# Spreading gathered rows in DRAM so that three transfers bring a chunk's operands

### Which function is being tuned?

```python
e = jnp.stack([tbl_0[ids[:, 0]], ..., tbl_38[ids[:, 38]]], axis=1)   # (2048, 39, 16)
x0 = h = e; outs = []
for W in (W0, W1):                       # 128 outputs each
    Wr = W[:, :, 0].reshape(Hout, 39, Hk)
    h = jnp.einsum('bfd,bqd,hfq->bhd', x0, h, Wr)
    outs.append(h)
z = jnp.sum(jnp.concatenate(outs, axis=1), axis=2)      # (2048, 256)
h = jnp.concatenate([z, dense_ctx], axis=1)
h = jnp.maximum(h @ W_top1 + b_top1, 0.0)
h = jnp.maximum(h @ W_top2 + b_top2, 0.0)
y = h @ W_top3
```

### Which lines change?

After a tile's rows are in `xq`, two transfers from DRAM to DRAM write them again with every row repeated as the operands need it: `xl` (126 rows of 8 KB per tile) and `xr` (168 rows). The two left operands of a chunk are then one transfer, and the four right ones are two; tile 0 still reads `xq`. The X blocks of two chunks are loaded together, after both are in `X1`, by eight transfers for the pair, and `XB` has three places instead of two. The rows of the next tile are written in the tile's first two chunks (before: in its second to fourth), spread in the third, and waited for in the fourth.

```diff
+LF = F + SHIFT[1]
+RF = 2
+RROWS = QROWS - RF
-NR = 2 * NRT
-NXB = 2
+NXB = 3
...
-        LEFT = sb("LEFT", [P, 2, 2, COLS])
-        R = sb("R", [P, NR, COLS])
+        LEFT = sb("LEFT", [P, 2, len(SHIFT), COLS])
+        R = sb("R", [P, 2, NRT, COLS])
...
+        def loads(u):
+            n = u // 2 + 1
+            return 16 * (n + min(n, CPT // 2))
...
+        def x1_place(u):
+            return int(u % NXB > (u ^ 1) % NXB)
...
+            def spread_rows(t):
+                first = xq[t, 0:LF, :]
+                turns = bass.AP(tensor=first.tensor, offset=first.offset, ap=[[P * D, LF], [P * D, ROT], [1, P * D]])
+                sp.dma_start(xl[t, :, :], turns).then_inc(xlr_written, 16)
+                sp.dma_start(xr[t, :, :], xq[t, RF:QROWS, :].unsqueeze(1).broadcast_to((RROWS, ROT, P * D))
+                             ).then_inc(xlr_written, 16)
+
-            def load_left(u, s):
+            def load_left(u):
                 t, c = u // CPT, u % CPT * COLS
-                at_least(sp, left_copied[s], u - 1)
-                if s == 0:
-                    at_least(sp, x1_filled, u - 1)
-                first = xq[t, SHIFT[s]:SHIFT[s] + F, c:c + COLS]
-                turns = bass.AP(tensor=first.tensor, offset=first.offset, ap=[[P * D, F], [P * D, ROT], [1, COLS]])
-                sp.dma_start(LEFT[0:FULL, s, u % 2, :],
-                             turns).then_inc(left_loaded[s][u % 2], 16)
...
+                for s in range(len(SHIFT)):
+                    at_least(sp, left_copied[s], u - 1)
+                at_least(sp, x1_filled, u - 1)
...
+                else:
+                    first = xl[t, 0:FULL, c:c + COLS]
+                    both = bass.AP(tensor=first.tensor, offset=first.offset,
+                                   ap=[[P * D, FULL], [ROT * (SHIFT[1] - SHIFT[0]) * P * D, len(SHIFT)], [1, COLS]])
+                    sp.dma_start(LEFT[0:FULL, u % 2, :, :], both).then_inc(left_loaded[u % 2], 16)
+
-            def load_right(u, k):
-                n = NRT * u + k
-                at_least(sp, z_done, J * (u - 2) + LAST_USE[k])
-                sp.dma_start(R[0:FULL, n % NR, :],
-                             xq[t, OFF[k]:OFF[k] + F, c:c + COLS].unsqueeze(1).broadcast_to((F, ROT, COLS))
-                             ).then_inc(right_loaded[n % NR], 16)
+            def load_right(u, h):
                 t, c = u // CPT, u % CPT * COLS
+                k = 2 * h
+                at_least(sp, z_done, J * (u - 2) + max(LAST_USE[k:k + 2]))
...
+                else:
+                    row = ROT * (OFF[k] - RF)
+                    first = xr[t, row:row + FULL, c:c + COLS]
+                    both = bass.AP(tensor=first.tensor, offset=first.offset,
+                                   ap=[[P * D, FULL], [ROT * (OFF[k + 1] - OFF[k]) * P * D, 2], [1, COLS]])
+                    sp.dma_start(R[0:FULL, u % 2, k:k + 2, :], both).then_inc(right_loaded[h][u % 2], 16)
-            def load_blocks(u):
-                sp.wait_ge(x1_low, u + 1)
-                at_least(sp, g_filled, NG * (u - NXB + 1))
+            def load_blocks(p):
+                sp.wait_ge(x1_low, 2 * p + 2)
+                at_least(sp, g_filled, NG * (2 * p - 1))
+                places = sorted((2 * p % NXB, (2 * p + 1) % NXB))
+                two = slice(places[0], places[1] + 1, places[1] - places[0])
                 for e in range(NB):
-                    sp.dma_start(XB[D * e:D * e + D, u % NXB, e, :, :, :].rearrange("p g s f -> p (g s f)").bitcast(F32),
-                                 X1[D * e:D * e + D, u % 2, :, :, :].rearrange("p g s f -> p (g s f)").bitcast(F32)
-                                 ).then_inc(xb_loaded[u % NXB], 16)
+                    sp.dma_start(XB[D * e:D * e + D, two, e, :, :, :].rearrange("p u g s f -> p u (g s f)").bitcast(F32),
+                                 X1[D * e:D * e + D, :, :, :, :].rearrange("p u g s f -> p u (g s f)").bitcast(F32)
+                                 ).then_inc(xb_loaded[p % 2], 16)
...
             for u in range(NU):
                 t, c = u // CPT, u % CPT
-                load_left(u, 0)
-                if u == 0:
...
-                else:
-                    load_left(u, 1)
-                    load_right(u, 3)
-                    if u >= 2:
-                        load_blocks(u - 2)
-                    load_right(u, 0)
-                    load_right(u, 1)
-                    load_right(u, 2)
+                load_left(u)
+                load_right(u, 0)
+                if u % 2 == 0 and u >= 2:
+                    load_blocks(u // 2 - 1)
+                load_right(u, 1)
                 if c == 1 and t >= 1 and t + 2 < NT:
                     load_hib(t + 2)
-                if c >= 1 and t + 1 < NT:
-                    write_rows(t + 1, c - 1)
+                if c == 0 and t + 1 < NT:
+                    write_rows(t + 1, 0)
+                    write_rows(t + 1, 1)
+                if c == 1 and t + 1 < NT:
+                    write_rows(t + 1, 2)
+                if c == 2 and t + 1 < NT:
+                    sp.wait_ge(xq_written, XW * (t + 2))
+                    spread_rows(t + 1)
                 if c == CPT - 1 and t + 1 < NT:
                     if t + 3 < NT:
                         load_idx(t + 3)
-                    sp.wait_ge(xq_written, XW * (t + 2))
+                    sp.wait_ge(xlr_written, 32 * (t + 1))
...
             def high_x1(u):
                 act.wait_ge(x1_filled, u + 1)
-                if u >= 2:
-                    act.wait_ge(xb_loaded[(u - 2) % NXB], 16 * NB * ((u - 2) // NXB + 1))
-                A(X1[:, u % 2, :, 0, 0:F], xt, ACT.Copy).then_inc(x1_high, 1)
+                p = u // 2 - 1
+                if p >= 0:
+                    act.wait_ge(xb_loaded[p % 2], 16 * NB * (p // 2 + 1))
+                A(X1[:, x1_place(u), :, 0, 0:F], xt, ACT.Copy).then_inc(x1_high, 1)
...
+    xl = nc.dram_tensor("xl", (NT, ROT * LF, P * D), F32, kind="Internal").ap()
+    xr = nc.dram_tensor("xr", (NT, ROT * RROWS, P * D), F32, kind="Internal").ap()
```

More of the change, by code:

```diff
@@ L96, in at_least, with dlrm @@
         engine.wait_ge(semaphore, value)
-def dlrm(nc, ids, tables, idst, idsl, iota, xq, hibd, ident, w0a, w0b, w1t, wt1, b1, wt2, b2, wt3, denset, y):
+def dlrm(nc, ids, tables, idst, idsl, iota, xq, hibd, ident, w0a, w0b, w1t, wt1, b1, wt2, b2, wt3, denset, xl, xr, y):
     ctx = ExitStack()
@@ L145, in dlrm @@
         W0S = G[:, :, :].rearrange("p f b -> p (f b)")[:, 0:2 * J * HID].rearrange("p (o t h) -> p o t h", o=2, h=HID)
[L146 to L149, removed]
+        WT2S = R[:, 0, 0:2, :].rearrange("p a (b m) -> p (a b) m", m=TOP2)
+        WTDS = R[0:DROWS, 0, 2, :]
+        TBS = R[0:HI, 1, 0:2, :].rearrange("p a c -> p (a c)")
+        TR1 = R[0:HI, 1, 2:4, :].rearrange("p a c -> p (a c)")
         TR2 = Z[0:HI, 0:2, :].rearrange("p a c -> p (a c)")
@@ L156, in dlrm @@
         LOF = Z[:, 3, 2 * P:3 * P]
-        M1 = R[:, 0:2, :]
-        M2 = R[:, 2:4, :]
-        YS = R[0:1, 4, :]
+        M1 = R[:, 0, 0:2, :]
+        M2 = R[:, 0, 2:4, :]
+        YS = R[0:1, 1, 0, :]
         M1H = ZH[:, 0:4, :]
@@ L190, in dlrm @@
         xq_written = sem("xq_written")
-        left_loaded = [[sem(f"left{s}_loaded{k}") for k in range(2)] for s in range(2)]
+        xlr_written = sem("xlr_written")
+        left_loaded = [sem(f"left_loaded{k}") for k in range(2)]
         left_copied = [sem(f"left{s}_copied") for s in range(2)]
         x1_filled, x1_high, x1_low = sem("x1_filled"), sem("x1_high"), sem("x1_low")
-        xb_loaded = [sem(f"xb_loaded{s}") for s in range(NXB)]
-        right_loaded = [sem(f"right_loaded{s}") for s in range(NR)]
+        xb_loaded = [sem(f"xb_loaded{s}") for s in range(2)]
+        right_loaded = [[sem(f"right{h}_loaded{k}") for k in range(2)] for h in range(2)]
         z_done, zh_done, zl_done, z_used = sem("z_done"), sem("zh_done"), sem("zl_done"), sem("z_used")
@@ new lines, in load_left @@
+            def load_left(u):
+                t, c = u // CPT, u % CPT * COLS
+                for s in range(len(SHIFT)):
+                    at_least(sp, left_copied[s], u - 1)
+                at_least(sp, x1_filled, u - 1)
+                if t == 0:
+                    for s in range(len(SHIFT)):
+                        first = xq[t, SHIFT[s]:SHIFT[s] + F, c:c + COLS]
+                        turns = bass.AP(tensor=first.tensor, offset=first.offset, ap=[[P * D, F], [P * D, ROT], [1, COLS]])
+                        sp.dma_start(LEFT[0:FULL, u % 2, s, :], turns).then_inc(left_loaded[u % 2], 16)
+                else:
[3 more added lines that the diff above has]
+                    sp.dma_start(LEFT[0:FULL, u % 2, :, :], both).then_inc(left_loaded[u % 2], 16)
@@ new lines, in load_right @@
+            def load_right(u, h):
+                t, c = u // CPT, u % CPT * COLS
+                k = 2 * h
+                at_least(sp, z_done, J * (u - 2) + max(LAST_USE[k:k + 2]))
```

(36 more changed lines are left out.)

### What did one profiled run look like?

The page is one execution under the profiler, slowest core; times in us unless marked ns, Lnnn a source line. Parts: engine busy times, 40 slices in busy tenths (PEclk is TensorE's granted clock), DMA queues, the critical chain, the costliest instruction groups (busy, mean ns, idle before and its releaser), DMA issues.

```text
span 1016.4 us, 15138 instructions
## 1 busy us (share of the span) xinstructions
PE 799.0 (79%) x4480; PEld 672.9 (66%) x4480; DVE 689.1 (68%) x1144; ACT 556.8 (55%) x1116; POOL 483.0 (48%) x500
## 2 busy tenths in 40 slices
PE   1158688877788787878788878878788778889998
PEld 0036476766677676767677767766677667777785
DVE  4368686877678776858787666867587777677222
ACT  2046465655556655646565555656566556567444
POOL 6777777665473727373655637272736500000000
PEclk9998698899989989999898997989999989899999
DMA  6386766758475856576575747574665656352000
GB/s 218 50 153 133 137 134 144 130 127 154 107 139 129 148 134 143 128 143 130 127 149 134 146 105 147 126 150 108 149 136 131 139 129 139 99 171 63 5 5 0
DMA packets 210585, 125.50 MB, mean 123 GB/s; under 512 B 144620, under 2 KB 162644, under 8 KB 210376
## 3 DMA queue, kind: packets, MB, share of 16 engines
q1 hardware_dynamic: 194632, 120.45, 47.1%
q0 software_dynamic: 15872, 4.09, 10.1%
HBM read 106.32 MB, written 7.64 MB: 112 GB/s over the span
## 4 chain that ended last, share of the span: by engine, by line
SPq 25%; DMA 24%; PE 20%; DVE 13%; issue 11%; POOL 4%; ACT 3%; DVEq 0%; ACTq 0%
SPq L295 15%; DMA R<-xq 14%; SPq L287 7%; DVE ZL L532 7%; DMA OB<-hibd 6%; DVE Z L526 5%; POOL X L388 4%; PE gl L692 4%; PE acc L643 3%; PE acc L645 2%; PE acc L644 2%; SPq L280 2%; DMA xq<-X 2%; PE gb L683 1%; PE gb L684 1%
## 5 line engine op out<-in xcount | busy, mean ns | idle before, releaser
L388 POOL DMA_INDIRECT X<-tbl,idx x496 | 482.8, 973 | 321.3 <-DMA idx<-ids 173.8
L406 ACT ACTIVATE ZH<-Z 117x512 fp32r<-117x512 f32 x448 | 280.8, 627 | 215.4 <-DVE Z L526 214.1
L526 DVE TENSOR_TENSOR Z<-lp,R 117x512 f32<-117x512 f32 x448 | 306.9, 685 | 86.9 <-DMA R<-xq 73.3
L643 PE MATMUL acc<-ZH,W0H 117*128 117x512 f32 x448 | 232.9, 520 | 166.8 <-DVE ZL L532 165.0
L532 DVE TENSOR_TENSOR ZL<-Z,ZH 117x512 fp32r<-117x512 f32 x448 | 306.4, 684 | 6.8 <-ACT ZH L406 4.6
L643 PEld LDWEIGHTS acc<-ZH,W0H 117*128 117x128 f32 x448 | 92.8, 207 | 192.4 <-DVE ZL L532 162.4
L692 PE MATMUL gl<-G,W 128*128 128x128 f32 x1248 | 215.3, 289 | 0.0
L692 PEld LDWEIGHTS gl<-G,W 128*128 128x128 f32 x1248 | 195.0, 204 | 5.1 <-issue 1.7
L644 PE MATMUL acc<-ZL,W0H 117*128 117x512 f32 x448 | 188.3, 420 | 0.0
L645 PE MATMUL acc<-ZH,W0L 117*128 117x512 f32 x448 | 187.7, 419 | 0.0
L428 ACT ACTIVATE G<-gb 128x320 f32<-128x320 f32 x256 | 110.1, 430 | 44.2 <-PE gb L685 38.6
(11 more groups left out here) (86 smaller groups left out, 560.0 us busy)
## 6 DMA issues: line engine op xcount, KB each, us to landing
R<-xq SPq DMA_DIRECT2D x256, 234.0 KB
LEFT<-xq SPq DMA_DIRECT2D x128, 234.0 KB
XB<-X SPq DMA_DIRECT2D x512, 20.0 KB
X<-tbl,idx POOLq DMA_INDIRECT x496
xq<-X SPq DMA_DIRECT2D x32, 152.0 KB
OB<-hibd SPq DMA_DIRECT2D x16, 256.0 KB, 5.8
W<-w1t SPq DMA_DIRECT2D x1, 2496.0 KB, 9.6
xq<-X SPq DMA_DIRECT2D x16, 96.0 KB
```

What stands on the lines that cost most here:

```text
L388: nc.gpsimd.indirect_dma_start(out=X[:, t % 2, i * D:(i + 1) * D], out_offset=None, in_=tables[f], in_offset=bass.IndirectOffsetOnAxis(ap= ...
L406: A(ZH[0:FULL, n % NH, :], Z[0:FULL, n % NZ, :], ACT.Copy).then_inc(zh_done, 1)
L526: TT(Z[0:FULL, n % NZ, :], lp[s][0:FULL, :], R[0:FULL, k % NR, :], ALU.mult).then_inc(z_done, 1)
L643: MM(out, W0H[r, j, :], ZH[r, n % NH, :], start=(j == 0), stop=False)
```

### How long did it take before?

| | |
|---|---|
| time, median of 3 runs | 1012.69 us (1006.71 to 1013.08) |
| the profiled execution | 1018.24 us, span 1016.4 us |
| TensorE (PE) busy | 799.0 us, 79% |
| VectorE (DVE) busy | 689.1 us, 68% |
| ScalarE (ACT) busy | 556.8 us, 55% |
| GpSimd (POOL) busy | 483.0 us, 48% |
| hardware queue of transfers (SyncE's) | 120.45 MB, 47.1% of 16 engines |
| granted TensorE clock, mean | 0.926 of full speed |

### What was predicted before the run?

The prediction took SyncE's in-order issue queue to bound the main loop. Removed VectorE waits of 68 in 510 us (13%) made 118 us over 64 chunks; counting 55%, 65 us, gave 948 us, range 905 to 995.

### What happened to the run time?

The kernel after the change takes 940.67 us (median of 4, 933.12 to 942.77), against 1010.17 us of the kernel before in the same comparison: a ratio of 0.93, 95% interval 0.9233 to 0.9366. The profiled execution has a span of 937.0 us against 1016.4.

What follows compares the result with a forecast made beforehand.

Steps and rivals of the forecast that it cites:

- the queue was the bound and would get slack: Main loop, SyncE's queue: about 9.5 us of issuing per 13.8 us chunk falls to 7.1, more likely 5.5.
- VectorE's waits would go: Main loop: waits for right operands (25.6 us), hot-index block (30.8) and half of X1's 23.5 go, 68 of 510 us.
- 118 us would be the full sum and 55% of it the yield: All 64 chunks of 13.8 us: 13% saves 118 us; 65 counted, as waits move to TensorE and paired blocks start late.
- the spread adds some 11 us of transfer work per tile: Transfer engines: 2.4 MB more per tile raises their load to about 45 of 51 us, tight but just enough.
- The rival that later loads would queue behind the spread: Spread saturates transfer engines; each tile pays 7 us against 5 saved, ending near 1040 us; chance of slower 0.12.

### Why was the prediction right?

The main cause is the issue time of SyncE's queue: before the change it issued operands and blocks for 618 us in all and stood between VectorE and its operands; the change cut that to 294, and the queue's part of the chain that ended last fell from 25% to 7%. What shows it is a pair of kernels that differ in nothing but how many transfers bring the same blocks into the same buffers behind the same waits: the kernel before with its blocks loaded for two chunks at once takes 921.4 us with eight transfers per pair of chunks and 1069.3 us with sixteen. With all of the issues put back into the changed kernel it took 1142.0 us.

In the Trainium skill, "Perfetto Trace Analysis", section "What 'DMA-bound' means", names this limit: the issuing engine's sequencer full of transfer slices, apart from the engines that move the data. The trace agrees: in the kernel with sixteen transfers, 16 issues of 0.59 us stand in a row, 0.63 us apart, while the transfer engines are busy for 0.62 of the time. The Trainium skill's "DMA: Bandwidth & Descriptors", section "Issuing engines are not separate DMA queues", says that the time to initiate a transfer "is usually small relative to the DMA itself". For one transfer the trace agrees: the right operands behind those issues took 2.98 us to land, where an issue takes 0.59 to 0.83. Added up in one queue, though, the issues set the pace.

Point by point, with the forecast at 948 us (905 to 995) and the time at 940.67:

- **That the queue was the bound and would get slack: right.** A chunk's issues were put at 9.5 us before and 5.5 to 7.1 after. By the medians of the changed kernel it is about 2 x 0.42 + 0.81 + 4 x 0.59 = 4.0 us: a paired right-operand issue from rows already spread costs 0.42 us, less than a single one from repeated rows (0.83).
- **That VectorE's waits would go (68 us of a 510 us stretch): the sum was right, its terms were not.** The wait for right operands went from 25.6 us to 0 and that for X1 from 23.5 to 0, where half had been counted. The wait for the hot-index block was counted as gone, but 21.7 of 30.8 us stayed: that transfer now stands behind the row writes, whose place moved forward, and it took 9 to 13 us in the chain that ended last where before it took 5 to 7. The wait for ScalarE's copy of H was to stay at 36.6 us and grew to 51.9. The errors nearly cancel: a product takes 12.7% less time, and 13% had been added up.
- **That 118 us would be the full sum and 55% of it the yield, since waits move to TensorE and the paired blocks start late: the size came near by luck, the reason was wrong.** The steady loop gave the full sum: 1.99 to 1.73 us per product, which over 448 products would be 113 us. Some waiting moved, but not only to TensorE: VectorE's wait for ScalarE's copy of H went from 61.9 to 96.0 us over the whole span, and in 200 to 800 us ScalarE's wait for left operands, which stand ahead of that copy, from 4.4 to 35.2. The gap between 113 and the measured 79 us of span lies in the first 200 us, which the prediction didn't look at. No time was won there, so the gain holds for 372 products only (94 us), and the changed kernel comes out 6 products behind, 70 against 76 (10 us). It is behind because tile 1's rows are written so early that the queue waits for gathers with operands behind it, and the first spread delays more operands. Writing tile 1's rows late, without its spread, brought 76 products by 200 us and 929.8 us, 11 us less.
- **That the spread adds some 11 us of transfer work per tile and is tight, but fits: it fits, with both numbers of the share too high and the cost missed.** A load of 45 of 51 us per tile was forecast, or 0.88. By the share of the transfer engines and the time of a tile in 200 to 800 us it went from 36 of 56 us to 41 of 49, or 0.85; written and not read, the spread took it from 36 of 49 to 43 of 53. So it added some 6 to 7 us, not 11. But the prediction gave the fitting load no price: written and not read, the spread with its earlier row writes cost 60 us (981.7 against 921.4), some 4 us for each of the 14 tiles. The three-transfer operands won most of it back: reading them from the spread rows, in the changed kernel's order of loads and with tile 1 written late, gave 929.8 us.

So the two halves don't add. Pairing the blocks alone gave 921.4 us and spreading the operands alone 929.7, against 940.7 for both. Either half takes the queue from 25% to 16% of the chain and both to 7%, but VectorE's steady rate is 341, 352 and 346 products in 600 us (302 before): less issuing than with one half won nothing further. The rival that later loads would queue behind the spread was a real cost, but it was outweighed.

Left open: how the 60 us split between the spread's bytes and the earlier row writes; whether the spread operands gain by their fewer issues or by their plainer rows, since no kernel read the spread rows in six transfers; why putting all issues back into the changed kernel cost as much as it did (1142.0 us), although it too has the sixteen block issues of a pair in one lump, and although ScalarE's wait for left operands grew most in it, to 240.3 us from 36.9 before the change; and how much of any difference is TensorE's granted clock. Its mean over the span went with the time in most kernels (0.926 before, 0.942 after, 0.968 with the pairs alone, 0.885 with the pairs in sixteen transfers), but was not varied by itself.

### What carries over to other kernels?

When one queue issues nearly everything, multiply counts by the duration of an issue and compare that with the loop's length: here a block issue took 0.59 us, whether it carried 20 or 40 KB, and halving the 8 per chunk made the kernel 91 us faster (921.4 against 1012.7). Try the cheapest cut alone before adding a second: here the second, with its extra traffic and earlier row writes, made the kernel 19 us slower than the first alone (940.7 against 921.4). When work is moved earlier in an in-order queue, look at the first tile, where what it waits for is not ready yet.

### What was unexpected in the hardware?

- The shortest issues of a kind went with the form of the transfer and not with its size: 0.78 us for rows read three times over, whether 234 KB of operands or 1,344 KB of spread rows, and 0.30 us for 468 KB of plain rows. A block issue had the same median, 0.59 us, for 20 KB and for 40 KB. The form alone doesn't set the time of each issue: with plain rows in 234 pieces of 2 KB the right operands had a median of 0.42 us and the left ones 0.81.
- Splitting the same block transfers in two made the kernel slower than the one before the change (1069.3 against 1012.7 us), though both issue 512 block transfers. The wait that grew most is VectorE's for X1, 130.6 us against 40.0: in the slower kernel the sixteen transfers of two chunks stand in one lump, and both places of X1 stay taken until the last has landed.
